# First unit selected two tables at a time with 512-column one-hots, products over four banks, ten selected tables in units two to seven

**Trace summary.** One profiled execution on the slowest core, in us unless ns is written; L12 is line 12 of the kernel. 1 busy time (PEld: TensorE's weight loads), 2 busy tenths in 40 slices (PEclk: granted clock), 3 DMA queues, 4 the chain that ended last, 5 costly groups with the idle time before them and its releaser, 6 DMA issues.

```text
span 361.1 us, 10643 instructions
## 1 busy us (share of the span) xinstructions
PE 346.6 (96%) x4380; PEld 333.8 (92%) x4380; DVE 234.5 (65%) x738; ACT 152.7 (42%) x225; POOL 254.3 (70%) x271
## 2 busy tenths in 40 slices
PE   4999988999999999999999999999999999999896
PEld 3899877999999999999999999999999999999685
DVE  3799998566866667556865658456865657744132
ACT  1356774444353544436334453536344443433300
POOL 6777777777777777777777777777777777777200
PEclk9999999999999999999999999999999999999999
DMA  7997965535545564455635555456645464343230
GB/s 188 306 262 231 271 136 147 119 102 105 116 107 112 129 116 114 104 113 114 122 107 117 122 110 127 93 111 118 123 105 109 114 116 111 74 98 72 65 56 7
DMA packets 76443, 44.87 MB, mean 124 GB/s; under 512 B 53277, under 2 KB 70285, under 8 KB 76396
## 3 DMA queue, kind: packets, MB, share of 16 engines
q1 hardware_dynamic: 66302, 26.60, 32.1%
q0 software_dynamic: 8448, 17.32, 19.9%
q10 hardware_dynamic: 1646, 0.29, 0.5%
HBM read 38.41 MB, written 5.76 MB: 122 GB/s over the span
## 4 chain that ended last, share of the span: by engine, by line
PE 73%; DMA 9%; DVE 8%; SPq 3%; POOL 2%; issue 2%; ACT 1%; ACTq 0%; POOLq 0%
PE chosen_ps L597 16%; PE chosen_ps L599 16%; PE product L628 13%; PE layer_ps L642 10%; PE turned L610 8%; PE layer_ps L671 7%; DVE onehot L410 5%; PE layer_ps L636 3%; DMA gram<-in_tbl 3%; DVE table_lo L416 2%; POOL rows L389 2%; DMA pairs<-gram_dram 2%; DMA gram_dram<-gram 2%; DMA rows<-in_tbl,ids 1%; PE layer_ps L676 1%
## 5 line engine op out<-in xcount | busy, mean ns | idle before, releaser
L389 POOL DMA_INDIRECT rows<-in_tbl,ids x264 | 253.5, 960 | 81.4 <-issue 74.1
L410 DVE TENSOR_SCALAR onehot<-ids_spread,row_of 128x256 fp32r<-128x256 int32 x608 | 189.1, 379 | 4.5 <-DMA ids_spread<-in_ids_rows 4.4
L597 PE MATMUL chosen_ps<-onehot,table_hi 128*128 128x256 f32 x568 | 149.9, 299 | 1.2 <-DVE onehot L410 1.2
L599 PE MATMUL chosen_ps<-onehot,table_lo 128*128 128x256 f32 x568 | 140.4, 282 | 0.0
L597 PEld LDWEIGHTS chosen_ps<-onehot,table_hi 128*128 128x128 f32 x568 | 107.7, 190 | 2.2 <-DVE onehot L410 1.7
L599 PEld LDWEIGHTS chosen_ps<-onehot,table_lo 128*128 128x128 f32 x568 | 108.2, 191 | 0.1
L506 ACT COPY eT<-chosen_ps 128x256 f32<-128x256 f32 x76 | 48.7, 640 | 74.8 <-PE chosen_ps L599 64.3
L494 ACT COPY eT<-turned 128x512 f32<-128x512 f32 (+1 forms) x72 | 48.4, 672 | 54.2 <-PE turned L610 52.8
L525 ACT COPY gram<-product 118x416 f32<-118x416 f32 x58 | 50.3, 921 | 47.6 <-PE product L628 47.5
L439 DVE TENSOR_SCALAR h1T<-layer_ps,b 128x128 f32<-128x128 f32 x62 | 21.6, 350 | 58.9 <-PE layer_ps L642 58.9
L628 PE MATMUL product<-eT 128*54 128x52 f32 x2048 | 57.9, 214 | 1.5 <-issue 0.8
(11 more groups left out here) (31 smaller groups left out, 89.8 us busy)
## 6 DMA issues: line engine op xcount, KB each, us to landing
ids_spread<-in_ids_rows SPq DMA_DIRECT2D x76, 128.0 KB
gram_dram<-gram SPq DMA_DIRECT2D x62, 87.8 KB
rows<-in_tbl,ids POOLq DMA_INDIRECT x264, 2.6
eT<-in_tbl SPq DMA_DIRECT2D x6, 512.0 KB, 7.9
pairs<-gram_dram SPq DMA_DIRECT2D x31, 58.5 KB
gram<-in_tbl SPq DMA_DIRECT2D x3, 512.0 KB, 7.4
xT<-in_xT SPq DMA_DIRECT2D x8, 128.0 KB, 5.9
w1p<-in_W_top SPq DMA_DIRECT2D x1, 702.0 KB
```

The lines of the kernel that those rows point to most:

```text
L389: nc.gpsimd.indirect_dma_start(out=rows[:, at % ROWS_RING, :], out_offset=None, in_=tables[TABLE_OF[f]], in_offset=bass.IndirectOffsetOnAx ...
L410: made = nc.vector.tensor_scalar(onehot[:, at % PARTS_RING, j, :], ids_spread[:, i % IDS_RING, :], row_of[:, c:c + 1], None, ALU.is_equal)
L597: nc.tensor.matmul(chosen_ps[i % 2][:, 0:UNIT], table_hi[:, k, c, :], hot, start=(c == 0), stop=False)
L599: last = nc.tensor.matmul(chosen_ps[i % 2][:, 0:UNIT], table_lo[:, k, c, :], hot, start=False, stop=(c == CELLS - 1))
```

**Timings so far.**

- time, median of 3 runs: 362.32 us (361.9 to 362.43)
- profiled execution: time, span: 362.98 us, 361.1 us
- TensorE matmul busy: 346.6 us (96%)
- VectorE busy: 234.5 us (65%)
- ScalarE busy: 152.7 us (42%)
- GpSimd busy: 254.3 us (70%)
- granted TensorE clock, mean: 0.999 of full

**Task.**

```python
e = jnp.stack([tbl_0[ids[:, 0]], ..., tbl_25[ids[:, 25]]], axis=1)      # 2048 x 26 x 128
sd = jnp.einsum('bfd,bd->bf', e, dense)                                 # dense: 2048 x 128
ss = jnp.einsum('bfd,bgd->bfg', e, e)
iu, ju = jnp.triu_indices(26, k=1)
z = jnp.concatenate([dense, sd, ss[:, iu, ju]], axis=1)                 # 128 + 351 columns
h = jnp.concatenate([z, dense], axis=1)                                 # 607 columns
h = jnp.maximum(h @ W_top1 + b_top1, 0.0)                               # 512
h = jnp.maximum(h @ W_top2 + b_top2, 0.0)                               # 256
y = h @ W_top3                                                          # 1
```

**Change tried.** The first unit takes its tables by twos: one VectorE instruction makes the one-hots of one cell for both tables (512 columns), and seven tables instead of four are used split there. A table is loaded into the room of its own low part and split in place, no longer in rooms lent by other tensors. The eight PSUM banks are dealt out anew: four for products, one each for turned lots and layers instead of two each, two for selections (four in the first unit). The four batches of products of a tile follow one another in slot 0, where two were in slot 0 and two in slot 2. Units five and six of the code select ten tables instead of nine.

```diff
 CHOICE = [25, 24, 23, 22, 20, 18, 13, 12, 7, 6]
-PER_UNIT = [9, 10, 10, 10, 10, 9, 9, 9]
+PER_UNIT = [9, 10, 10, 10, 10, 10, 10, 9]
...
+SPLIT_FIRST = [2, 3, 4, 5, 6, 7, 8]
+LOWER_AT = {(0, 3): [2], (0, 7): [3], (2, 3): [4], (2, 7): [5], (4, 3): [6], (4, 7): [7], (6, 3): [8]}
+UPPER_AFTER = {0: [6], 2: [7, 8], 4: [0], 6: [1], 8: [9]}
 SPLIT_ORDER = SPLIT_FIRST + [k for k in range(NS) if k not in SPLIT_FIRST]
-GRAM_ROOMS = 3
...
-    return {0: (0, 1), 2: (2, 3)}.get(m, ())
+    return range(BATCHES) if m == 0 else ()
...
+def parts_through(i):
+    return TABLE_PARTS * (i + 1 if i >= PER_UNIT[0] else min(i | 1, PER_UNIT[0] - 1) + 1)
...
         table_hi = sb("table_hi", [P, NS, CELLS, P], F32R)
+        with nc.sbuf_tensor("table_raw", [P, NS, CELLS, P], F32) as table_raw:
+            pass
         table_lo = sb("table_lo", [P, NS, CELLS, P], F32R)
         rows = sb("rows", [P, ROWS_RING, P])
...
-        raws = [rooms[SPLIT_ORDER.index(k)] for k in range(NS)]
+        raws = [table_raw[:, k, :, :].rearrange("p c d -> p (c d)") for k in range(NS)]
...
-        turned = [pb(f"turned{i}", [P, 4, P]) for i in range(2)]
-        product = [pb(f"product{i}", [P, 512]) for i in range(2)]
-        layer_ps = [pb(f"layer_ps{i}", [P, 512]) for i in range(2)]
+        turned = pb("turned", [P, 4, P])
+        product = [pb(f"product{i}", [P, 512]) for i in range(BATCHES)]
+        layer_ps = pb("layer_ps", [P, 512])
         chosen_ps = [pb(f"chosen_ps{i}", [P, 512]) for i in range(2)]
...
         def bank_of(job, p):
-            return chosen_ps[p] if job == TILES - 1 and p < 2 else layer_ps[(PIECES * job + p) % 2]
+            if job == TILES - 1:
+                return [chosen_ps[0], chosen_ps[1], product[1], product[2], product[3], layer_ps, product[0]][p]
+            return product[0] if job == TILES - 2 and p % 2 else layer_ps
+        def chosen_bank(u, k):
+            return (chosen_ps + product[2:])[k % 4] if u == 0 else chosen_ps[(FIRST_SPREAD[u] + k) % 2]
...
-                if T == 0:
-                    sp.wait_ge(table_lo_ready, NS)
...
-            load_spread(0, 0)
-            load_table(0)
+            for k in range(2):
+                load_spread(0, k)
+                load_table(k)
             sp.dma_start(ids[:, EARLY_IDS:TILES, :], ids_cols[:, EARLY_IDS:TILES, :]).then_inc(ids_in[1], 16)
-            load_spread(0, 1)
-            load_table(1)
-            load_spread(0, 2)
-            load_spread(0, 3)
-            load_table(2)
+            for k in range(2, 4):
+                load_spread(0, k)
+                load_table(k)
             load_x(0)
-            for k in range(3, PER_UNIT[0]):
+            for k in range(4, PER_UNIT[0]):
                 load_table(k)
-                if k + 1 < PER_UNIT[0]:
-                    load_spread(0, k + 1)
+                if k % 2:
+                    load_spread(0, k - 1)
+                    load_spread(0, k)
             load_x(1)
             for k in range(PER_UNIT[0], NS):
                 load_table(k)
...
+            def make_parts_of(tables):
+                k0 = tables[0]
+                for k in tables:
+                    dve.wait_ge(spread_in[k % IDS_RING], 16 * (k // IDS_RING + 1))
+                for c in range(CELLS):
+                    at = TABLE_PARTS * k0 + c
+                    if at >= PARTS_RING:
+                        dve.wait_ge(parts_used, at - PARTS_RING + 1)
+                    nc.vector.tensor_scalar(onehot[:, at % PARTS_RING, :, :].rearrange("p j s -> p (j s)"),
+                                            ids_spread[:, k0 % IDS_RING:k0 % IDS_RING + 2, :]
+                                            .rearrange("p j s -> p (j s)"),
+                                            row_of[:, c:c + 1], None, ALU.is_equal).then_inc(parts_made, 1)
+                    for k in LOWER_AT.get((k0, c), []):
+                        lower_part(k)
             def lower_part(k):
                 dve.wait_ge(table_hi_ready, SPLIT_ORDER.index(k) + 1)
+                if k not in SPLIT_FIRST and k < PER_UNIT[0]:
+                    dve.wait_ge(parts_used, parts_through(k))
...
-            for k in range(PER_UNIT[0]):
-                for h in range(TABLE_PARTS):
-                    if h == TABLE_PARTS // 2 and k in SPLIT_FIRST:
-                        lower_part(k)
-                    make_part(0, TABLE_PARTS * k + h)
+            for tables in twos():
+                if len(tables) == 2:
+                    make_parts_of(tables)
+                else:
+                    for h in range(TABLE_PARTS):
+                        make_part(0, TABLE_PARTS * tables[0] + h)
...
-                    if u == 1:
-                        act.wait_ge(table_lo_ready, PER_UNIT[0])
-                act.wait_ge(parts_used, TABLE_PARTS * (i + 1))
+                act.wait_ge(parts_used, parts_through(i))
                 nc.scalar.copy(eT[:, t:t + 2, :, :, FIELDS - 1 - k].rearrange("p t q i -> p t i q"),
...
-                if T == 0 and m == 0:
-                    act.wait_ge(table_lo_ready, GRAM_ROOMS)
...
-            upper_part(1)
-            for k in range(PER_UNIT[0]):
-                copy_chosen(0, k)
-                if k in EARLY_LOTS:
-                    copy_lot(0, EARLY_LOTS[k])
-                if k == 6:
+            for k in SPLIT_FIRST[:4]:
+                upper_part(k)
+            for tables in twos():
+                for k in tables:
+                    copy_chosen(0, k)
+                for n in EARLY_LOTS.get(tables[0], []):
+                    copy_lot(0, n)
+                if tables[0] == 6:
                     copy_dense(0)
-                for n in {0: [3], 2: [5], 4: [7], 6: [0], 7: [2], 8: [4, 6, 8, 9]}.get(k, []):
-                    upper_part(n)
+                for k in UPPER_AFTER[tables[0]]:
+                    upper_part(k)
...
+            def select_cell(u, k, c, hot):
+                if u == 0 and k not in SPLIT_FIRST:
+                    return nc.tensor.matmul(chosen_bank(u, k)[:, 0:UNIT], raws[k][:, c * P:(c + 1) * P],
+                                            hot.bitcast(F32), start=(c == 0), stop=(c == CELLS - 1))
+                nc.tensor.matmul(chosen_bank(u, k)[:, 0:UNIT], table_hi[:, k, c, :], hot, start=(c == 0), stop=False)
+                return nc.tensor.matmul(chosen_bank(u, k)[:, 0:UNIT], table_lo[:, k, c, :], hot,
+                                        start=False, stop=(c == CELLS - 1))
...
+            def begin_table(u, k):
+                i = FIRST_SPREAD[u] + k
+                if u == 0 and k not in SPLIT_FIRST:
+                    pe.wait_ge(raw_in[k], 16)
+                elif u <= 1 or k >= PER_UNIT[u - 1]:
+                    pe.wait_ge(table_hi_ready, SPLIT_ORDER.index(k) + 1)
+                    pe.wait_ge(table_lo_ready, SPLIT_ORDER.index(k) + 1)
+                ahead = 4 if u == 0 else 2
+                if i >= ahead:
+                    pe.wait_ge(chosen_out, i - ahead + 1)
...
+            def select_two(tables):
+                for k in tables:
+                    begin_table(0, k)
+                for c in range(CELLS):
+                    at = TABLE_PARTS * tables[0] + c
+                    pe.wait_ge(parts_made, at + 1)
+                    for j, k in enumerate(tables):
+                        last = select_cell(0, k, c, onehot[:, at % PARTS_RING, j, :])
+                    last.then_inc(parts_used, 1)
...
-                if L >= 2:
-                    pe.wait_ge(lots_out, L - 1)
+                if L >= 1:
+                    pe.wait_ge(lots_out, L)
...
-                at = T * BATCHES + m
...
-                if at >= 2:
-                    who = copier((at - 2) // BATCHES, (at - 2) % BATCHES)
-                    pe.wait_ge(products_out[who], copied(who, (at - 2) // BATCHES, (at - 2) % BATCHES))
+                if T >= 1:
+                    who = copier(T - 1, m)
+                    pe.wait_ge(products_out[who], copied(who, T - 1, m))
...
-                        last = nc.tensor.matmul(product[m % 2][half * HALF:half * HALF + PAIR * FIELDS,
+                        last = nc.tensor.matmul(product[m][half * HALF:half * HALF + PAIR * FIELDS,
...
-                if j >= 2:
-                    pe.wait_ge(layer_out, j - 1)
+                if job == TILES - 2 and p == 1:
+                    who = copier(TILES - 1, 0)
+                    pe.wait_ge(products_out[who], copied(who, TILES - 1, 0))
+                if 0 < j < PIECES * (TILES - 1):
+                    pe.wait_ge(layer_out, j - 1 if job == TILES - 2 and p > 0 else j)
...
-            for k in range(PER_UNIT[0]):
-                select(0, range(k * CELLS, (k + 1) * CELLS))
-                if k in EARLY_LOTS:
-                    transpose_lot(0, EARLY_LOTS[k])
+            for tables in twos():
+                if len(tables) == 2:
+                    select_two(tables)
+                else:
```

(43 more changed lines are left out.)

**After the run.** Run time went up by 1.5%.

| | before | after |
|---|---|---|
| time, median | 362.36 us (361.9 to 362.43) | 368.05 us (365.87 to 370.74, 4 runs) |
| ratio, 95% interval | 1 | 1.015 (1.0104 to 1.0197) |
| profiled execution: time, span | 362.98, 361.1 us | 367.85, 366.0 us |
| TensorE, VectorE, ScalarE, GpSimd busy | 346.6, 234.5, 152.7, 254.3 us | 342.9, 233.9, 154.1, 252.7 us |

A forecast was written before the change was run, and what follows sets the result against it. VectorE was taken to bound up to about 60 us, TensorE until about 328 us, GpSimd and TensorE together the end. 362.3 - 1 (TensorE at the last tile earlier) - 0.6 (tail) - 1 (fewer switches) = 359.7 us, range 356.5 to 363.2 us.

The forecast's parts named there:

- the first unit would get no later and TensorE would gain 4 us in it: Unit zero: VectorE sets the pace; TensorE credited its waits of 0.76, 1.16, 1.24 us and about 1 us loose pacing: 4 us.
- the 0.58 us reckoned: Unit zero on VectorE: a 512-column one-hot should take about 0.58 us, against one-hots 0.32 us apart, saving 1.7 us.
- GpSimd would be done 5.0 us sooner: GpSimd's end: four gathers fewer in units five and six, 4 x 1.25 = 5.0 us earlier, mostly not collected.
- two more tables cost TensorE 3.2 us: Units five and six: each added selected table costs 1.9 us less two saved transposes, net +1.6 us, +3.2 us in all.
- fewer changes between products and selections give 1 us: TensorE: fewer switches between products and selections may give 1 us more.
- the single layer bank costs "some waits": Layer bank where two pieces share a slot: some waits, no size given, taken off TensorE's about 1 us earlier arrival.
- a way to a slower kernel: Unit zero waits for two tables, three subtractions add 1.2 us, single banks cost waits; near 364 us, slower chance 0.16.
- the tail gets 0.6 us shorter: Tail: the burst of products removes a 0.24 us wait for a copy and the second copy round, 0.6 us.
- TensorE and GpSimd end together: End of the kernel before: set by both, last gather landing at 338.05 us, TensorE's other work finished at 336.75 us.

**Why the prediction was wrong.**

The main cause of the measured outcome is the first unit by twos. With it put back alone, one table at a time, and all else of the change kept, the kernel took 363.59 us instead of 368.05 us; the kernel before took 362.4 us. The prediction was 359.7 us, from 356.5 to 363.2 us.

- **That the first unit would get no later and TensorE would gain 4 us in it: wrong, this is the step that failed.** The products of the first tile started at 41.75 us instead of 38.04 us. VectorE set the pace, as was said, but its path was not summed, and rows that come late were not thought of (next point). Instead of 4 us being gained, the first layer piece came 4.1 us late, at 66.94 us instead of 62.81 us. VectorE began at 7.62 us instead of 5.58 us, behind the second table's ids. It then stopped 4.87 us for the third table's high part, put in the middle of the first pair, where it had stopped 1.59 and 0.92 us before (its timeline in the kernel before stands below the list). Three more subtractions of 1.2 us came ahead. Against that a one-hot of 512 columns cost 0.40 to 0.42 us, not the 0.58 us reckoned, so 32 of them saved some 7 us, not 1.7 us (by the prediction's own figures, 2 x 0.32 us against 0.58 us, it would be 1.9 us). And VectorE stopped 0.96 and 0.84 us with its ring full, because TensorE stood before turned lots. The last one-hot of the unit was done at 38.5 us instead of 35.3 us.
- **That GpSimd would be done 5.0 us sooner: half right.** GpSimd started its last gather at 332.8 us instead of 335.5 us, so 2.8 us of the 5.0 us were left. But the wide one-hots held GpSimd up: three gathers of the first unit took 2.0 to 2.4 us instead of 0.94 us, and the 21st started at 33.09 us, 4.1 us late. With one-hots of 256 columns and nothing else changed it started at 28.82 us. TensorE waited 0.92 and 2.56 us for such rows. With the turned lots later, the third table's subtraction moved back and TensorE kept busy at the start, it was spared those stops (first products at 38.64 us). VectorE then ran with fewer stops too and the 21st gather came at 37.29 us, so TensorE waited 3.29 us for the rows of the second tile, and the total was no better, 369.63 us.
- **That wider one-hots are good for VectorE and bad for GpSimd at once: not seen.** With one-hots of 256 columns in pairs the gathers were in time and VectorE was too slow (first products 44.33 us, 372.82 us); with 512 columns VectorE was faster (first products 41.75 us) and the gathers were late. Neither form of the pairs reached the single tables.
- **That the ids of the second unit would come in time: taken for granted.** In the changed kernel they are asked for at 46.69 us instead of 41.02 us and land at 52.55 us; VectorE waited 2.50 us for them. The kernel before has no such wait. What this wait costs alone was not run.
- **That two more tables cost TensorE 3.2 us: about right.** With nine tables put back in units five and six TensorE took 257.5 us instead of 260.3 us from the first layer piece to the last products but one, 2.8 us less. The time fell only from 368.05 to 367.17 us; the intervals allow 3 us as well as nothing.
- **That fewer changes between products and selections give 1 us: right in kind, too small.** With products in two slots again the kernel took 371.49 us, 3.4 us more (4.5 us by the ratios). The steady part shows it: 41.18 us for a unit of ten tables instead of 41.76 us. This gain hid the price of the two tables and a stop of 1.07 us at 208.31 us for which the profile shows no cause, so that the steady part was as long as before (260.3 us from the first layer piece to the last products but one in both).
- **That the single layer bank costs "some waits": too small.** Two banks in one stage gave 1.9 us back (366.18 us): the stretch between the products of the last two tiles fell from 18.30 to 16.44 us. It was the second cause in size. The prediction did name a way to a slower kernel, by the later start, the three subtractions and the single banks, with 364 us and a chance of 0.16; its places were right, the slow gathers were not in it, and its size was short by 4 us.
- **That the tail gets 0.6 us shorter: right in kind, too small.** From the last products to the end it took 20.4 us instead of 22.2 us, and 20.5 to 21.5 us in the eight variants, whose last products run in one piece too: 0.7 to 1.8 us less than before.
- **That TensorE and GpSimd end together: no longer so.** Started late, TensorE reached the last lots at 343.36 us, when their rows had long landed. GpSimd's earlier end could not be collected.

VectorE in the kernel before:

```profile
5.58 3.62 DVE L410 TENSOR_SCALAR onehot<-ids_spread,row_of 128x256 fp32r<-128x256 int32 x12 [4.41 <-DMA ids_spread<-in_ids_rows]
10.79 1.23 DVE L416 TENSOR_TENSOR table_lo<-gram,table_hi 128x1024 fp32r<-128x1024 f32 x1 [1.59 <-ACT table_hi L481]
...
17.87 1.23 DVE L416 TENSOR_TENSOR table_lo<-gram,table_hi 128x1024 fp32r<-128x1024 f32 x1 [0.92 <-ACT table_hi L481]
```

The four parts undone alone (first unit, layer banks, two tables, burst) give 4.5 + 1.9 + 0.9 - 3.4 = 3.9 us of 5.7 us by the medians and 3.8 + 2.1 + 1.0 - 4.5 = 2.4 us of 5.4 us by the ratios, each part uncertain by some 2 to 2.6 us. So only the first and the last part are clear of the noise in the times, and the rest of the loss is not assigned to single edits; the one bank for turned lots (waits of 1.44 and 0.85 us) was not tried alone. Within the first unit, what the late start of VectorE, the third table's subtraction and the slow gathers cost each is not shown either.

The Trainium skill, "SBUF — State Buffer", section "Who interferes with whom", says that a VectorE instruction in a two-port mode, if issued first, holds the port pair shared with GpSimd for its whole length, and that GpSimd is starved meanwhile of the port time in which it writes the descriptors of its DMAs. The trace agrees for part of the 512-column form (0.94 us becomes 2.41 us twice, but stays 0.97 us for a gather at 24.74 us, beside the same instructions), and for the same operation with 256 columns it shows next to nothing: 0.94 us beside unbroken runs of them. There the measurement decides. That the port is the means was not measured; that the 512-column form is the cause was.

**What to carry to other kernels.**

Before a VectorE instruction is made wider, look at what GpSimd does beside it: one form of an instruction can be faster for VectorE and still make single gathers more than twice as long. In the start of this kernel the work taken off TensorE was worth nothing, because VectorE and late rows set the pace: sum the path of each engine by itself there, first operand to last. Moving a stop away proves only what it did to the next mark; follow it to a later one, as here the first layer piece, which came at 65.45 to 72.17 us in all eight kernels with the tables in pairs, against 62.81 us before and 63.56 us with single tables.

**What the runs showed of the hardware.**

- A one-hot of 128x256 (int32 to fp32r) came every 0.32 us, one of 128x512 every 0.40 to 0.42 us: twice the columns for 1.3 times the time. In the start of the changed kernel, with the wide form, three gathers took 1.99 to 2.41 us instead of 0.94 us, and up to 3.21 us where VectorE stopped less; others beside the same form took 0.97 us. With the narrow form all took 0.94 to 0.97 us but the very first (1.10 us) and one of 1.76 us beside a subtraction. A subtraction of 128x1024 held a gather only sometimes: before the change a gather at 23.96 us took 0.94 us beside one, another at 18.13 us took 1.78 us.
- TensorE fell to the lower level around its first tables, after 3.97 us without a matmul; the kernel before stood 3.48 us there and stayed at 1.00. The changed kernel in windows (from:to length, TensorE, its weight load, VectorE, ScalarE, GpSimd busy with counts, granted clock, DMA share, GB/s):

```profile
8.00:10.00 2.00, 0.73 (x2) 0.68 (x3) 1.29 (x4) 0.00 (x0) 1.70 (x2) 0.77 1.02 320
10.00:12.00 2.00, 2.00 (x7) 1.53 (x6) 0.00 (x0) 0.00 (x0) 1.39 (x3) 0.50 0.87 214
12.00:14.00 2.00, 2.00 (x10) 1.72 (x9) 0.00 (x0) 0.92 (x1) 1.70 (x2) 0.88 1.05 381
```

  A clock of 0.50 is 1.2 GHz of 2.4 GHz, and 16 records took 5.28 us where the next 16 took 3.72 us. With TensorE kept busy until 8.4 us they took 3.69 us, but it then stood 2.83 us for one-hots and the next 16 took 5.41 us, at 0.59 and 0.56 in the windows from 16 to 20 us. In the kernel with the products in two slots the clock fell a second time, to 0.50 from 23 to 26 us, after a stop of only 1.92 us.
- A run of 128 product records follows at 26 ns each (3.34 us); the change of slots for half of it cost 0.29 us for each tile.
